# Attention steps of a unit in alternating order of width

**Profile.** The page is one execution under the profiler, slowest core; times in us unless marked ns, Lnnn a source line. Parts: engine busy times, 40 slices in busy tenths (PEclk is TensorE's granted clock), DMA queues, the critical chain, the costliest instruction groups (busy, mean ns, idle before and its releaser), DMA issues. The chain is left out here.

```text
span 1389.8 us, 22947 instructions
## 1 busy us (share of the span) xinstructions
PE 1234.7 (89%) x8011; PEld 870.6 (63%) x8011; DVE 1006.8 (72%) x2544; ACT 698.2 (50%) x1462; POOL 359.7 (26%) x386
## 2 busy tenths in 40 slices
PE   6777636999999999999699999999986779999997
PEld 6666401333333333332299999999976768888887
DVE  7689977999999999985165556555662478888873
ACT  3355401777777778777544555354533333333332
POOL 1056461112211221387101000000041344444110
PEclk9999855999999999999799999999998799999999
DMA  8068899364565456512325324442232512222100
GB/s 298 2 146 173 174 144 178 41 90 64 78 88 86 64 81 89 95 48 61 92 97 204 121 78 159 167 174 91 101 125 68 152 31 61 69 69 69 39 16 31
DMA packets 110579, 139.55 MB, mean 100 GB/s; under 512 B 30772, under 2 KB 77558, under 8 KB 110464
## 3 DMA queue, kind: packets, MB, share of 16 engines
q1 hardware_dynamic: 103840, 123.65, 38.1%
q0 software_dynamic: 6144, 13.65, 3.9%
q10 hardware_dynamic: 480, 0.79, 0.4%
HBM read 92.68 MB, written 48.10 MB: 101 GB/s over the span
## 5 line engine op out<-in xcount | busy, mean ns | idle before, releaser
L954 ACT ACTIVATE probs<-scoreT 128x512 f32<-128x512 f32 (+3 forms) x768 | 326.1, 497 | 116.7 <-PE scoreT L910 110.7
L872 PE MATMUL score<-kst,qst 96*128 96x512 bf16 (+3 forms) x768 | 252.3, 345 | 28.5 <-DMA vst<-v_rows 22.3
L979 DVE CUSTOM_DVE_ANT_0 score<-score,queue 128x512 f32<-128x512 f32 (+3 forms) x512 | 246.2, 507 | 42.4 <-PE score L872 36.0
L910 PE MATMUL scoreT<-qst,kst 99*128 99x512 bf16 (+3 forms) x768 | 238.9, 333 | 12.2 <-issue 7.9
L910 PEld LDWEIGHTS scoreT<-qst,kst 99*128 99x128 bf16 x768 | 73.4, 98 | 196.7 <-ACT probs L954 138.5
L983 DVE TENSOR_REDUCE rowmax<-score 128x1 f32<-128x512 f32 x256 | 175.6, 686 | 8.5 <-PE score L872 8.5
L891 PE MATMUL outps<-probs,vst 128*17 128x512 f32 (+3 forms) x1536 | 162.3, 494 | 3.5 <-ACT outT L948 1.3
L838 POOL TENSOR_SCALAR_AFFINE_SELECT probs<-probs 128x512 f32<-128x512 f32 x128 | 81.6, 638 | 320.4 <-ACT probs L954 320.3
L1381 DVE TENSOR_TENSOR hlo<-hidden,hhi 128x320 fp32r<-128x320 f32 x128 | 81.7, 638 | 76.3 <-ACT hhi L1322 76.3
L872 PEld LDWEIGHTS score<-kst,qst 96*128 96x128 bf16 x768 | 75.9, 99 | 90.3 <-DMA vst<-v_rows 22.8
L1322 ACT CAST hhi<-hidden 128x320 fp32r<-128x320 f32 x128 | 58.9, 461 | 134.8 <-DVE hidden L1377 134.8
(11 more groups left out here) (279 smaller groups left out, 3194.2 us busy)
## 6 DMA issues: line engine op xcount, KB each, us to landing
qk_parts<-parts SPq DMA_DIRECT2D x32, 384.0 KB, 2.9
qst<-qk_parts SPq DMA_DIRECT2D x96, 128.0 KB, 7.3
kst<-qk_parts SPq DMA_DIRECT2D x90, 128.0 KB, 7.9
fresh<-in_L_ffn_wg SPq DMA_DIRECT2D x8, 1024.0 KB, 7.3
fresh<-in_L_ffn_wu SPq DMA_DIRECT2D x8, 1024.0 KB, 9.4
raw<-in_L_ffn_wd SPq DMA_DIRECT2D x8, 1024.0 KB, 11.6
state<-attn_t SPq DMA_DIRECT2D x14, 512.0 KB, 3.9
queues<-zeros SPq DMA_DIRECT2D x10, 512.0 KB, 7.3
```

Of the source, the lines that this page charges most:

```text
L872: nc.tensor.matmul(bank[:, 0:width], qst[q][0:STACK, h, qt * P:(qt + 1) * P], kst[q][0:STACK, h, k0:k0 + width], start=True, stop=True).th ...
L910: nc.tensor.matmul(scoreT[m % NTURNED][:, off:BANK], kst[q][:, h, j * P:(j + 1) * P], qst[q][:, h, qc * BANK + off:(qc + 1) * BANK], start ...
L954: nc.scalar.activation(probs[s % 3][:, h, off:BANK], scoreT[m % NTURNED][:, off:BANK], ACT.Exp).then_inc(exp_done, 1)
L979: nc.vector.tensor_tensor_reduce(out=bank, in0=bank, in1=causal[:, BANK - width:BANK], scale=1.0, scalar=-3e38, op0=ALU.add, op1=ALU.max, ...
```

**Old kernel.**

| what | value |
|---|---|
| time, median of 3 runs (lowest, highest) | 1388.84 us (1386.01, 1389.62) |
| profiled execution: its time, its span | 1391.79 us, 1389.8 us |
| PE, DVE, ACT, POOL busy, share of the span | 89%, 72%, 50%, 26% |
| value products, first and last start | 241.5 us, 678.8 us |
| transposed score matmul (L910), mean of one, 512 / 384 / 256 / 128 columns | 384 / 331 / 279 / 228 ns |
| exponential (L954), mean of one, 512 / 128 columns | 606 / 278 ns |
| row maximum of 512 columns (L983) | 686 ns |

**Computes.**

```python
q = jnp.einsum('bld,dhe->blhe', x, Wq)
k = jnp.einsum('bld,dhe->blhe', x, Wk)
v = jnp.einsum('bld,dhe->blhe', x, Wv)
a = jnp.einsum('bqhd,bkhd->bhqk', q, k) / Dh ** 0.5
a = jnp.where(mask, a, NEG_INF)          # mask: lower triangle
a = jax.nn.softmax(a, axis=-1)
o = jnp.einsum('bhqk,bkhd->bqhd', a, v)
return jnp.einsum('blhe,hed->bld', o, Wout)
```

**Change tried.** A tuple gives the order of the key tiles in each chunk, and the accumulation in PSUM ends with the last of that order. The widths of a unit are then 512, 256, 384, 128, and 512, 512, 512, 384, 512, 256, 512, 128. The masked steps follow from the list. The order of the row-maximum tiles, the slots, the lag of two steps and the places of the copies stay.

```diff
-STEPS = [(qc, j) for qc in range(L // BANK) for j in range((qc + 1) * TPC)]
+STEP_ORDER = [(0, 2, 1, 3), (0, 1, 2, 5, 3, 6, 4, 7)]
+STEPS = [(qc, j) for qc in range(L // BANK) for j in STEP_ORDER[qc]]
 NS = len(STEPS)
 MASKED_STEPS = [s for s, (qc, j) in enumerate(STEPS) if j >= qc * TPC]
...
                     for h in range(4):
                         mm = nc.tensor.matmul(outps[32 * h:32 * h + VW, off:BANK], vst[q][:, j, h * VW:(h + 1) * VW],
                                               probs[s % 3][:, h, off:BANK], start=j == 0,
-                                              stop=j == (qc + 1) * TPC - 1)
+                                              stop=j == STEP_ORDER[qc][-1])
                     mm.then_inc(pv_done, 1)
```

**Estimate beforehand.** It took each attention slot to end by TensorE or VectorE, whichever has more to do. Moved TensorE time sums to zero, 0.16 us hides behind VectorE, so -0.16 us a unit, -2.5 us in sixteen, 1386.3 us; range 1378 to 1394.

**Outcome.** The edit cost 0.55% of the run time.

The kernel became slower: 1395.64 us (median of 6 runs, 1393.13 to 1398.54) against 1388.22 us before (6 runs, 1386.01 to 1390.22). The ratio is 1.0055, with a 95% interval of 1.0036 to 1.0074.

The account below looks back on a forecast made before the run.

Parts of the forecast that it names:

- The rest is paid and repaid at TensorE's price: Attention slots other than 1 and 2: moved TensorE time counts in full, leaving -0.16 us a unit.
- dismissed ScalarE by its busy share: Attention stage: ScalarE has slack, 21.42 us busy in 28.00, so TensorE or VectorE ends each slot.
- The strongest way to the other side: Full product drains VectorE 0.42 us, relieved slots VectorE-held: net +0.3 us a unit, 1393.5 us; slower by over 0.3%: 0.22.
- no work is added: Whole change: it adds and removes no work, only moves columns between slots; moved TensorE time sums to zero.
- the run of full steps gains: Second chunk: the run of five full steps shrinks to three, a small gain; slots 6 and 7 -0.16 and -0.05 us.
- the 0.16 us put into slots 1 and 2: Slots 1 and 2: TensorE time of +0.11 and +0.05 us added there hides behind VectorE and costs nothing.

**Why the prediction was wrong.**

It forecast 1386.3 us, a gain of 0.16 us in each of sixteen alike units; the kernel lost 7.4 us (ratio 1.0055, 1.0036 to 1.0074) and fell outside the range. Below, the time of a slot is that from its value product to the next slot's, and units are counted from 0.

**The main cause.** The new order of the second chunk makes the attention stage longer in two ways: every steady unit loses 0.32 us, of which 0.24 goes again when the full exponentials of a chain through ScalarE are cut short (27.63 us a unit), and one unit stalls where GpSimd holds up VectorE. The stage's value products from first to last take 444.49 us after 437.13. Of these 7.36 us the stall in unit 13 is 4.38 and the steady units 0 to 11 are 3.82; unit 12 adds 0.17, and units 14 and 15 give back 1.01. With the order of the second chunk alone changed, a steady unit took 27.83 us (27.55 before, 27.87 with both chunks) and the stall was there as well.

**The stall, which the forecast didn't have.** It multiplied a steady unit by sixteen. In units 12 and 13 GpSimd also sends tokens and subtracts expert weights, and in unit 13 VectorE's small cast of the row maxima took 1.93 us in place of 0.17 and ended 0.05 us behind GpSimd's subtraction; TensorE waited 2.79 us for it and then went on at a granted clock of 0.50. Slot 8 of that unit took 5.51 us after 2.90, and slot 9, where the clock was low, 3.98 after 2.34. With that one piece of expert weights, ScalarE's rounding and GpSimd's subtraction, moved three slots later and all else alike, the cast took 0.17 us, the clock stayed at 1.00, the stage took 441.06 us, and the kernel 1390.99 us, a ratio to before of 1.0019 (1.0002 to 1.0035). That fits the lock that the Trainium skill tells of (SBUF — State Buffer, "Who interferes with whom"): VectorE and GpSimd share one pair of ports, and whoever takes it first shuts the other out for the whole instruction. The trace agrees in where the waits end: the small operations at 618.64 and 619.74 ended 0.06 and 0.05 us behind GpSimd's mask and subtraction. It doesn't agree in who was first: the cast is recorded from 0.60 us ahead of the subtraction. What held it in that time is open, and so is what puts the two in step in unit 13. That it is GpSimd's new mask in slot 7 was tried and fell: with that mask issued one slot later, slot 8 still took 5.60 us and the kernel 1399.17 us.

**"The rest is paid and repaid at TensorE's price": this step of the forecast failed.** The forecast took each slot to end by TensorE or VectorE, whichever has more to do in it, and moved TensorE's columns among the slots at their full price; it got -0.16 us a unit, and measured was +0.32. The signs and sizes of slots 3, 4, 5 and 11 were right, and those of slot 6 nearly so. Of the 0.48 us between the two, slot 10 has 0.21, slot 8 0.16, slot 0 0.10; the rest cancels but for 0.01. Slot 8, relieved of columns, gave nothing back, and in slot 10 a chain through a third engine took more than the columns.

- *Slot 10 (2.12 to 2.44 us, forecast +0.11) ends by a chain through ScalarE.* The lag of two steps and the new alternation, whose period is two, put a full value product into a slot whose own step is full and whose next is narrow. The fourth score matmul stands behind the product, its full exponential waits for that matmul, and the third score matmul of the next slot waits for the exponential to free its bank: 0.98 + 0.43 + 0.51 + 0.14 + 0.38 = 2.44 us (the 0.51 and 0.14 are an estimated split of 0.65). With that exponential cut to 128 columns the slot took 2.20 us, close to the 2.23 that the columns gave; with VectorE's maxima cut instead it stayed at 2.44, though VectorE lay idle for 1.07 us. The forecast had dismissed ScalarE by its busy share, 21 of 28 us.
- *Slot 0 (2.12 to 2.49, forecast +0.27) is the same case only in part.* The exponential's cut frees 0.10 us, but slot 1 takes it back (1.87 to 1.97), so that the two slots together stay at 4.36 us. VectorE's cut frees nothing in slot 0 and 0.05 us in slot 1, and with both cuts the two take 4.31. What ends this pair isn't shown.
- *Slot 8 (2.58 both times, forecast -0.16) has two limits*, VectorE's maxima with the small operations between them, and the same chain. Cutting the exponential alone freed 0, the maxima alone 0.08 us, both 0.17. TensorE's relief there was worth nothing.

**"The strongest way to the other side"**, the rival that the full product in slot 0 drains VectorE for good and that the relieved slots are held by VectorE, had the size of the steady loss, +0.3 us a unit, and part of its reason: VectorE did run dry for 0.51 us in slot 0, and slot 8 was no slot of TensorE's. But shorter maxima freed nothing in slot 0, slots 3 and 11 did give their 0.21 us back, and slot 10 was neither engine's. So its +0.3 was near the mark in part by luck, and the 1393.5 us that it made of it lacked the stall too.

**What was right:** that no work is added, that the run of full steps gains (slots 6 and 7 fell by 0.26 us together, 0.21 forecast), and that the 0.16 us put into slots 1 and 2 mostly hide (they grew by 0.09 us together). The first chunk's order does little in all: with the second chunk's alone a unit took 27.83 us, with both 27.87.

**What to carry to other kernels.**

In a ring of few banks an engine that is a quarter idle can end a slot: besides columns, add up the chain from one buffer's release to the next, and look at which steps meet in one slot once the lag is counted. An alternation whose period equals the pipeline's lag puts heavy beside heavy and evens nothing out. And look apart at the units that run beside other work: a change of tenths of a microsecond can bring two engines into step there, and one bad meeting cost more here (4.38 us) than the change in twelve units (3.82).

**What the runs showed of the hardware.**

- A VectorE operation of 0.17 us can stand for 1.93 us behind GpSimd. It is recorded from 0.41 us into an indirect transfer of 0.99 us until 0.05 us behind the subtraction of 1.28 us that GpSimd started 0.02 us after that transfer. A transfer by itself didn't hold it up: with that subtraction moved away and a transfer next, the same cast 0.40 us into the transfer took 0.17 us. With a mask next, a small operation 0.41 us into a transfer took 0.60 us in place of 0.17. So the wait went with what GpSimd had next; why isn't shown.
- A wait of 2.79 us in a stream of matmuls that was dense before brought the granted clock down to 0.50, and the value product behind it took 1.47 us where 0.84 is usual; a wait of 1.01 us left it at 1.00. By the Trainium skill (TensorE: Matmul & The Clock Gate, "The HAM clock gate (the "warmup" mystery)") the throttled state is the default, and activity releases it. The trace after agrees: between 241 us and the last value product the clock fell behind the long wait only, and it was back at 1.00 from 628 us.
- A long wait isn't the only thing that the fall can follow. In the trace of the kernel before, the clock was at 0.50 at 657 us, in unit 15, and a value product took 1.91 us where 1.05 is usual, though in the 3 us ahead TensorE had been busy for 2.33 us and had waited no longer than 0.28 us at a time:

```profile
653.00:656.00 3.00, 2.33 (x16) 0.74 (x15) 0.00 (x0) 2.99 (x8) 2.83 (x4) 1.00 0.14 49
657.00:658.00 1.00, 1.00 (x8) 0.00 (x0) 0.00 (x0) 0.00 (x0) 0.83 (x2) 0.50 0.42 125
```

```profile
656.17 1.91 PE L891 MATMUL outps<-probs,vst 128*17 128x512 f32 x8 [0.28 <-ACT outT L948]
```

- The steady pipeline repeats to 0.01 us from unit to unit, so that differences of 0.05 us in a slot can be read from a single trace.
